# Tables padded to 128 partitions, the first one loaded in halves, and lower parts, slices and single transposes in a new order

**Profiler page.** One profiled execution on the slowest core, in us unless ns is written; L12 is line 12 of the kernel. 1 busy time (PEld: TensorE's weight loads), 2 busy tenths in 40 slices (PEclk: granted clock), 3 DMA queues, 4 the chain that ended last, 5 costly groups with the idle time before them and its releaser, 6 DMA issues.

```text
span 369.1 us, 14184 instructions
## 1 busy us (share of the span) xinstructions
PE 349.8 (95%) x6024; PEld 305.1 (83%) x6024; DVE 247.6 (67%) x1012; ACT 173.5 (47%) x332; POOL 259.0 (70%) x272
## 2 busy tenths in 40 slices
PE   6999898979899999999999999999999999999997
PEld 6777686968789989898888987889878987887796
DVE  4998896881949949498548948499366967440330
ACT  2699894172433534254523624245432535234533
POOL 3888887777777777777777777777777777777200
PEclk9899999999999999999999999999999999999999
DMA  7999932262265223552263422652143521512300
GB/s 191 271 252 261 287 94 52 59 189 55 59 175 146 63 53 91 143 151 60 52 175 77 132 59 54 174 151 59 52 131 102 169 56 53 153 50 56 106 5 2
DMA packets 25132, 41.70 MB, mean 113 GB/s; under 512 B 6411, under 2 KB 15251, under 8 KB 25069
## 3 DMA queue, kind: packets, MB, share of 16 engines
q1 hardware_dynamic: 16476, 23.21, 22.7%
q0 software_dynamic: 8448, 17.32, 18.0%
q10 hardware_dynamic: 144, 0.26, 0.5%
HBM read 40.76 MB, written 0.01 MB: 110 GB/s over the span
## 4 chain that ended last, share of the span: by engine, by line
PE 70%; POOL 16%; issue 6%; DVE 4%; ACT 2%; DMA 2%; DVEq 0%; POOLq 0%
PE lookup_ps L378 28%; POOL rows L354 16%; PE gram_ps L405 10%; PE tower_ps L437 8%; PE tower_ps L445 7%; PE rows_ps L389 6%; PE tower_ps L435 4%; DVE one_hot L879 4%; PE tower_ps L452 2%; DMA ids_all<-in_ids_wide 1%; PE tower_ps L421 1%; ACT features L639 1%; DMA rows<-in_tbl,index 1%; PE lookup_ps L581 1%; PE lookup_ps L586 0%
## 5 line engine op out<-in xcount | busy, mean ns | idle before, releaser
L354 POOL DMA_INDIRECT rows<-in_tbl,index x264 | 258.2, 978 | 84.5 <-issue 78.0
L879 DVE TENSOR_SCALAR one_hot<-ids_all,row_number 125x256 fp32r<-125x256 int32 (+1 forms) x547 | 181.3, 402 | 26.9 <-PE lookup_ps L378 19.5
L378 PE MATMUL lookup_ps<-one_hot,part_hi 125*128 125x256 f32 (+1 forms) x562 | 157.7, 313 | 5.7 <-DVE part_lo L868 3.5
L378 PE MATMUL lookup_ps<-one_hot,part_lo 125*128 125x256 f32 (+1 forms) x562 | 150.8, 301 | 0.0
L378 PEld LDWEIGHTS lookup_ps<-one_hot,part_hi 125*128 125x128 f32 x562 | 107.2, 191 | 15.9 <-ACT features L639 4.3
L890 DVE STREAM_TRANSPOSE work<-work 128x32 f32<-128x32 f32 x416 | 54.2, 193 | 83.8 <-ACT work L665 83.2
L378 PEld LDWEIGHTS lookup_ps<-one_hot,part_lo 125*128 125x128 f32 x562 | 107.5, 191 | 3.4
L639 ACT COPY features<-lookup_ps 128x256 f32<-128x256 f32 x56 | 36.8, 669 | 69.2 <-PE lookup_ps L378 69.1
L405 PEld LDWEIGHTS gram_ps<-features 128*26 128x26 f32 x4096 | 43.0, 103 | 23.4 <-issue 12.9
L405 PE MATMUL gram_ps<-features 128*26 128x26 f32 x4096 | 51.7, 191 | 6.5 <-ACT features L648 3.5
L437 PE MATMUL tower_ps<-work,w1z 105*128 105x256 f32 (+1 forms) x168 | 41.0, 379 | 0.0
(11 more groups left out here) (67 smaller groups left out, 168.0 us busy)
## 6 DMA issues: line engine op xcount, KB each, us to landing
ids_all<-in_ids_rows SPq DMA_DIRECT2D x56, 128.0 KB, 3.6
rows<-in_tbl,index POOLq DMA_INDIRECT x264
ids_all<-in_ids_wide SPq DMA_DIRECT2D x9, 256.0 KB, 8.5
w1z<-in_w SPq DMA_DIRECT2D x8, 252.0 KB
w1z<-in_w SPq DMA_DIRECT2D x8, 240.0 KB
rows<-in_tbl SPq DMA_DIRECT2D x4, 448.0 KB
w1z<-in_w SPq DMA_DIRECT2D x8, 210.0 KB
work<-in_tbl SPq DMA_DIRECT2D x2, 560.0 KB
```

The lines of the kernel that those rows point to most:

```text
L354: nc.gpsimd.indirect_dma_start(rows[:, k % RING, i, :], None, tables[(GATHERED + ONE_HOT[NO - 1:])[n]], bass.IndirectOffsetOnAxis(ap=index ...
L378: mm = nc.tensor.matmul(lookup_columns(k), part[:, c, :], one_hot_of(i), start=(c == 0 and part is part_hi[u]), stop=(c == slices[u] - 1 a ...
L879: nc.vector.tensor_scalar(one_hot_of(i), ids_of(k)[0:ROWS, :], row_number[0:ROWS, int(slices[u] != min(slices)), c:c + 1], None, ALU.is_eq ...
```

**Starting point.**

| what | before |
|---|---|
| median of 3 runs (lowest to highest) | 370.92 us (369.62 to 375.8) |
| the profiled execution: its time / its span | 370.9 us / 369.1 us |
| TensorE matmuls busy | 349.8 us (95%) |
| GpSimd busy | 259.0 us (70%) |
| VectorE busy | 247.6 us (67%) |
| ScalarE busy | 173.5 us (47%) |
| chain that ended last, by engine | PE 70%, POOL 16%, issue 6%, DVE 4% |

**Reference program.**

```python
# 2048 samples, 26 tables of 1,000 to 125,000 rows x 128, all float32
e = stack([tbl_f[ids[:, f]] for f in range(26)], axis=1)
combined = concatenate([dense[:, None, :], e], axis=1)          # 2048 x 27 x 128
inter = einsum('bnd,bmd->bnm', combined, combined)[:, triu]     # 351 pairs per sample
h = concatenate([dense, inter, dense], axis=1)                  # 2048 x 607
h = relu(h @ W_top1 + b_top1)                                   # 512
h = relu(h @ W_top2 + b_top2)                                   # 256
y = h @ W_top3                                                  # 2048 x 1
```

**Change tried.** Each looked-up table is padded with zero rows so that 128 partitions hold it (still 8 or 10 slices) and is loaded by one DMA in place of two; the first table is loaded in two halves of four slices. The pieces of the first layer's weights are padded to 128 rows and loaded by one DMA in place of three. The first ids now go out on SyncE's queue and the first indices on ScalarE's. In the head VectorE makes the first table's lower parts ahead of its one-hot slices; for the other nine tables it makes all its one-hot slices and then the lower parts, where it used to interleave them. The fifth unit of an odd tile is turned before lookup 6 and not after it.

```diff
-ROWS = 125
-SPRAY = 112
+ROWS = 128
+FIRST = 4
@@ SyncE
-                for c in range(ZSLICES):
-                    at = 2 * D + job % 2 * NPAIRS + sum(ZROWS[:c])
-                    sp.dma_start(w1_slices[0:ZROWS[c], c, :], w1[at:at + ZROWS[c], :]).then_inc(w1z_landed, 16)
+                at = 2 * D + job % 2 * ZSLICES * P
+                sp.dma_start(w1_slices, w1[at:at + ZSLICES * P, :].rearrange("(c p) n -> p c n", p=P)).then_inc(w1z_landed, 16)
...
-            sp.dma_start(index[:, 0:NG + 1], ids_cols[:, 0:NG + 1]).then_inc(first_index_landed, 16)
+            load_ids(0)
+            sp.dma_start(stage[0][:, 0:FIRST * D], raw_table(0)[:, 0:FIRST * D]).then_inc(first_raw_landed, 16)
+            sp.dma_start(stage[0][:, FIRST * D:], raw_table(0)[:, FIRST * D:]).then_inc(raw_landed[0], 16)
...
-                sp.dma_start(stage[u][0:SPRAY, :], raw_table(u)[0:SPRAY, :]).then_inc(raw_landed[u], 16)
-                sp.dma_start(stage[u][SPRAY:ROWS, :], raw_table(u)[SPRAY:ROWS, :]).then_inc(raw_landed[u], 16)
-                if u == 0:
+                if u:
+                    sp.dma_start(stage[u], raw_table(u)).then_inc(raw_landed[u], 16)
+                else:
@@ TensorE, in the loop over the groups (ScalarE's copies alike)
                 turn_rows(odd, 2)
                 turn_rows(odd, 3)
+                fifth(odd)
                 ahead(6)
-                fifth(odd)
                 gram(odd, 0, 0)
@@ ScalarE
-            act.dma_start(ids_of(0), ids_wide[0, :].partition_broadcast(P)).then_inc(ids_landed[0], 16)
-            for u in range(AHEAD):
+            act.dma_start(index[:, 0:NG + 1], ids_cols[:, 0:NG + 1]).then_inc(first_index_landed, 16)
+            act.wait_ge(first_raw_landed, 16)
+            nc.scalar.copy(part_hi[0][:, 0:FIRST, :].rearrange("p c d -> p (c d)"), stage[0][:, 0:FIRST * D]).then_inc(hi_ready, 1)
+            act.wait_ge(raw_landed[0], 16)
+            nc.scalar.copy(part_hi[0][:, FIRST:, :].rearrange("p c d -> p (c d)"), stage[0][:, FIRST * D:]).then_inc(hi_ready, 1)
+            for u in range(1, AHEAD):
                 upper_part(u)
@@ VectorE
             for u in range(NO):
-                early = 4 if u else 8
+                mine = slices[u] - SCALAR_SLICES[u]
+                early = 0 if u else mine
                 for c in range(early):
                     make_one_hot(0, u, c)
-                mine = slices[u] - SCALAR_SLICES[u]
                 for c in range(0, slices[u], 2):
                     lower_part(u, c)
-                    if early + c // 2 < mine:
-                        make_one_hot(0, u, early + c // 2)
-                for c in range(early + slices[u] // 2, mine):
+                for c in range(early, mine):
                     make_one_hot(0, u, c)
```

More of the change, by code:

```diff
@@ L158, in build @@
         raw_landed = [sem(f"raw_landed{u}") for u in range(NO)]
+        first_raw_landed = sem("first_raw_landed")
         ids_landed = [sem(f"ids_landed{i}") for i in range(IDS_RING)]
@@ L363, in lookup @@
                 if group == 0:
-                    pe.wait_ge(hi_ready, u + 1)
+                    pe.wait_ge(hi_ready, u + 2 if u else 1)
                 if group == 2 and u < EARLY:
@@ L374, in lookup @@
                         pe.wait_ge(one_hot_ready, vector_through(i))
+                    if group == 0 and u == 0 and c == FIRST:
+                        pe.wait_ge(hi_ready, 2)
                     if group == 0 and c % 2 == 0:
@@ L428, in layer1 @@
                     pe.wait_ge(dense_t_landed[job % 2], (job // 2 + 1) * 16)
-                    pe.wait_ge(w1z_landed, (job + 1) * 16 * ZSLICES)
+                    pe.wait_ge(w1z_landed, (job + 1) * 16)
                     if job == 0:
@@ L591, in _ @@
             pe.wait_ge(lookup_copied, lookups_through(LAST))
-            pe.wait_ge(w1z_landed, GROUPS * 16 * ZSLICES)
+            pe.wait_ge(w1z_landed, GROUPS * 16)
             pe.wait_ge(last_copied["pairs"], ZSLICES)
@@ L628, in upper_part @@
             def upper_part(u):
-                act.wait_ge(raw_landed[u], 32)
+                act.wait_ge(raw_landed[u], 16)
                 nc.scalar.copy(part_hi[u][:].rearrange("p c d -> p (c d)"), stage[u]).then_inc(hi_ready, 1)
@@ L864, in lower_part @@
             def lower_part(u, c):
-                if c == 0:
-                    dve.wait_ge(raw_landed[u], 32)
-                    dve.wait_ge(hi_ready, u + 1)
+                if u == 0 and c == 0:
+                    dve.wait_ge(first_raw_landed, 16)
+                    dve.wait_ge(hi_ready, 1)
+                elif c == (0 if u else FIRST):
+                    dve.wait_ge(raw_landed[u], 16)
+                    dve.wait_ge(hi_ready, u + 2)
                 nc.vector.tensor_tensor(part_lo[u][:, c:c + 2, :].rearrange("p c d -> p (c d)"), stage[u][:, c * D:(c + 2) * D],
@@ L948, with whole @@
     w1 = np.asarray(inputs["W_top1"])
+    def whole(a):
+        return np.concatenate([np.asarray(a), np.zeros((-len(a) % P, *a.shape[1:]), a.dtype)])
     place = {}
@@ L953 @@
             place[a, b] = D + len(place)
-    w1_order = list(range(D)) + list(range(D + NPAIRS, 2 * D + NPAIRS))
+    w1_order = [list(range(D)), list(range(D + NPAIRS, 2 * D + NPAIRS))]
     for order in (ORDER[SHARED:] + ORDER[:SHARED], ORDER):
-        w1_order += [place[min(order[a], order[b]), max(order[a], order[b])] for b in range(1, NODES) for a in range(b)]
+        w1_order += [[place[min(order[a], order[b]), max(order[a], order[b])] for b in cols for a in range(b)] for cols in ZCOLS]
     build(
@@ L962 @@
         given("ids_cols", ids[:, GATHERED + ONE_HOT[NO - 1:]].reshape(TILES, TILE, NG + 1).transpose(1, 0, 2).reshape(TILE, TILES * (NG + 1))),
-        [given(f"tbl_{f}", inputs[f"tbl_{f}"]) for f in range(TABLES)],
-        given("w1", w1[w1_order]),
+        [given(f"tbl_{f}", whole(inputs[f"tbl_{f}"]) if f in ONE_HOT else inputs[f"tbl_{f}"]) for f in range(TABLES)],
+        given("w1", np.concatenate([whole(w1[rows]) for rows in w1_order])),
         given("w2", inputs["W_top2"]),
```

**Forecast.** The prediction took TensorE to bound the kernel (matmuls 95% busy), with GpSimd's gathers close behind. It summed 370.9 - 1.9 (fifth unit) + 0.3 (later lower part) = 369.3 us, range 366.0 to 371.8 us.

**Effect.** Slower: a run takes 2.3% more time than it did.

| | kernel before | changed kernel |
|---|---|---|
| median | 373.36 us (369.62 to 376.12, 4 runs) | 382.58 us (379.69 to 387.54, 4 runs) |
| ratio to before, 95% interval | 1 | 1.0231 [1.0178, 1.0284] |
| first pair products start, in the profiled executions | 57.80 us | 54.32 us |
| gathers issued by 50 us | 29 | 19 |
| 63rd gather starts | 92.13 us | 104.73 us |

The change made the kernel slower, by 2.3% (1.8% to 2.8%). The profiled execution of the changed kernel took 387.54 us, the slow one of its four (granted clock 0.973 over its span, 0.982 in the other three), so the ratio leaves it out, sizes are taken from the ratios, and the profile serves for the mechanism.

What follows compares the result with a forecast made beforehand.

Steps and rivals of the forecast that it cites:

- GpSimd as a fixed floor: Whole kernel: GpSimd's last gather ends by 344.4 us, nothing in the change quickens it, so much larger gains become waits.
- The head: At the start: first matmul perhaps half a microsecond earlier; one late table's lower part 1.6 us later, 0.3 us staying.
- The fifth unit ahead of lookup 6: After the head: 3.5 us of waits for ScalarE's copy go, 1.6 us of new waits come; about 1.9 us back.
- Padding without a price: Padded loads: the number of slices, and so of matmuls, stays as it was; the sum has no term for it.
- The way to come out slower: At the start: VectorE paces every table, about 0.4 us for each of nine, and gathers start late; about 374 us.

**Why the prediction was wrong.**

The change made the kernel 2.3% slower (ratio 1.0231, interval 1.0178 to 1.0284), where about 369 us was forecast, within a range up to 371.8 us. The main cause: in the head VectorE now makes a table's lower parts in one run and its 512-column one-hot slices in another, and these runs, the slices above all, hold up the gathers that GpSimd issues. With the old alternating order put back and everything else of the change kept, the kernel took 371.15 us, 0.6% less than before the change; so in the changed kernel the order costs about 2.9%, 10.8 us. Made alone in the kernel before, the new order cost 1.6%.

- **GpSimd as a fixed floor: the step that failed.** The prediction saw that the gathers run without a break and come close behind TensorE, took 978 ns and 0.3 us of issue for each as given, and asked only whether the change would quicken them; that it could slow them stood in its sum at nothing. It did not ask what sets that length in the head. The trace had the sign: 1.20 us per gather from 15 to 50 us, when VectorE made slices and lower parts in turn, and 0.94 us later. With the new order the gathers of that stretch took 2.46 us, single ones 4.54 us; 19 instead of 29 were issued by 50 us; the 63rd came 12.6 us later, and TensorE waited 11.3 us for rows instead of 1.3 us. With each 512-column slice of the changed kernel made as two of 256 columns, in the same order, the gathers of that stretch took 0.98 us and TensorE did not wait for rows (that kernel took 379.9 us, as its head was 12 us longer).
- **The head: wrong, by a misread line.** The prediction took the new order to be slices first, lower parts after, and charged 1.6 us for a later lower part, 0.3 us of it lasting. From the second table on it is the reverse. The order left the head's own length alone, and the new loads made it quicker: the first pair products start at 57.80 us before, at 57.66 us with the order alone, at 54.32 us with the whole change and at 54.10 us with the whole change but the order. The first matmul, forecast half a microsecond earlier, came 0.7 us earlier (8.70 us, 9.41 us before). The 3.5 us of the head bought nothing in the changed kernel, for the rows that come next arrived later.
- **The fifth unit ahead of lookup 6: right in kind and size.** Forecast 1.9 us (a wait of 3.5 us less a new one of 1.6 us). The new wait measured 1.7 us, and the move made alone took 2.0 us off (ratio 0.9947, interval 0.9914 to 0.9981).
- **Padding without a price: right.** All of the change but the order gave 0.9942, and the moved unit alone 0.9947; padding, halves and queues together leave no difference that shows. They made the head 3.7 us shorter (with the old order), but the first gather began only 1.2 us sooner (4.86 us, 6.03 us before), and the transposes after the wait for rows 1.5 us sooner (94.46 us, 95.94 us before).
- **The way to come out slower: another mechanism.** The prediction's was VectorE pacing each table and gathers that start late, for 374 us. TensorE waited for VectorE less than before (1.4 us for lower parts, 3.5 us before), and the gathers started sooner (4.85 us, 6.03 us before). They were slow, not late to start.

The waits for rows had a second cost behind them. TensorE's granted clock, 1.00 from 50 to 110 us before, was 0.85 in that stretch of the profiled execution: it went to the lower level (1.2 GHz) beside each of the four waits of 2.6 to 3.1 us (0.50 from 60 to 64 us and from 68 to 72 us, 0.62 from 92 to 96 us, 0.59 from 108 to 112 us). There one lookup matmul followed another every 0.21 us, and every 0.12 us at the higher level (2.4 GHz). With the new order alone in the kernel before it went there beside one wait of 5.2 us (0.50 from 84 to 88 us). How much of the 2.9% is waiting and how much is clock, no run separates.

The Trainium skill, SBUF — State Buffer, section "Who interferes with whom", says that VectorE and GpSimd share one pair of SBUF ports, that a `tensor_scalar` in a two-port mode takes it for the whole instruction, and that a DMA stalled by VectorE is one issued by GpSimd and starved in its descriptor generation. Here the traces agree on the slices (`tensor_scalar`): beside them gathers took up to 4.54 us, and the hold went on past one instruction, through a run of eight. The same section of the Trainium skill says that a `tensor_tensor` with both inputs in SBUF contends with GpSimd's reads, but that a probe did not see one stall DMAs. With the new order alone in the kernel before, the trace shows more than that probe: a gather beside five lower parts (`tensor_tensor`, both inputs in SBUF) took 1.76 us and ended 0.8 us after them, while VectorE was idle. Others passed such runs in 0.95 us.

What stays open: why the same order cost 1.6% in the kernel before and 2.9% with the rest of the change, and why some gathers slip between two slices: width alone does not decide it, as beside the first table's eight 512-column slices (4.96 to 8.22 us) of the changed kernel a gather passed in 1.28 us. The difference in time goes with the gathers: their sum grew by 6.2 us (258.2 to 264.4 us) in the kernel before and by 14.0 us (258.3 to 272.3 us) with the rest of the change. In the changed kernel VectorE no longer waits for late ids after its first slices (6.1 us of such waits in all before, 3.1 us after), so its runs follow each other without a pause; that this is the reason was not tried.

**What to carry to other kernels.**

When GpSimd's DMAs run without a break, VectorE's order is part of their cost: look at what a gather takes beside each kind of VectorE instruction, not at its mean over the span (978 ns before hid 0.94 us and 1.20 us; 1031 ns after hid 4.54 us). Grouping equal instructions can leave VectorE's own stage as long as it was and still lose, where another engine lives on the alternation. Alternating them left room here. So did narrower instructions, but these made the head 12 us longer (first pair products at 66.35 us, 54.32 us with the wide ones); that they pay where VectorE has time to spare was not tried.

**What the hardware showed beyond that.**

A gather can be held through a whole run of eight instructions, not just to the end of the one in progress: 4.54 us in place of 0.94 us, to 0.1 us after the last. Eight slices of 512 columns (3.25 us) can do this; with each slice made in two halves, no run of sixteen slices of 256 columns (4.87 us, 5.01 us) did.

The narrow slices do not leave GpSimd's way, though. From 5 to 50 us 18 of the 110 narrow ones took 0.55 us where the median is 0.34 us, and each of the 18 began 0.5 us into a gather and ended 0.1 us after it; the 71 wide slices of the changed kernel all took 0.47 to 0.49 us. The reading is that both forms meet the gather at the same point, and that beside the narrow form it is VectorE that waits.
